# A four-layer graph network: which columns of edges ScalarE fetches, and in how many parts

## What was changed

ScalarE's columns are every 84th in layers 0, 1 and 3, where they were every 56th in layers 0 and 3 and every 112th in layer 1. That makes 17, 17 and 17 columns, where there were 26, 14 and 27. In layers 0 and 3 each comes in six parts, of 24 or 16 rows, over six steps, where it came in four of 32; layer 1 had six already. The first part is fetched seven steps ahead of use in all three layers. Layer 1 looks up 14 columns of each 112 (196 in all, where there were 182); layers 0 and 3 keep 13 of 112 (169 and 182), two of them at other places. What is left is GpSimd's: 1353, 1324 and 1338 columns, where there were 1344, 1341 and 1328.

```diff
-        LOOK_AT = (6, 14, 24, 32, 40, 48, 58, 66, 74, 82, 92, 100, 108)
-        LOOK_PERIOD, N_AT = 8 * HEAD, len(LOOK_AT)
+        OFTEN = (6, 14, 22, 30, 38, 46, 56, 62, 70, 78, 86, 94, 102, 108)
+        LOOK_AT = {0: (6, 14, 22, 32, 40, 48, 58, 66, 74, 84, 92, 100, 108), 1: OFTEN, 3: (6, 14, 22, 32, 40, 48, 58, 66, 74, 84, 92, 100, 108)}
+        LOOK_PERIOD = 8 * HEAD
...
-        ACT_STRIDE, ACT_EVERY, ACT_FIRST, ACT_LEAD = 56, {0: 1, 1: 2, 3: 1}, {0: 2, 1: 1, 3: 1}, {0: 6, 1: 7, 3: 6}
+        ACT_STRIDE, ACT_EVERY, ACT_FIRST, ACT_LEAD = 84, {0: 1, 1: 1, 3: 1}, {0: 1, 1: 1, 3: 1}, {0: 7, 1: 7, 3: 7}
         QUARTERS = [(0, 32), (32, 32), (64, 32), (96, 32)]
-        ACT_PARTS = {0: QUARTERS, 1: [(0, 24), (24, 24), (48, 24), (72, 24), (96, 16), (112, 16)], 3: QUARTERS}
+        SIXTHS = [(0, 24), (24, 24), (48, 24), (72, 24), (96, 16), (112, 16)]
+        ACT_PARTS = {0: SIXTHS, 1: SIXTHS, 3: SIXTHS}
...
-                looks = [LOOK_PERIOD * q + a for q in range(LOOK_FROM[l], PERIODS) for a in LOOK_AT] if l in LOOKING else []
+                looks = [LOOK_PERIOD * q + a for q in range(LOOK_FROM[l], PERIODS) for a in LOOK_AT[l]] if l in LOOKING else []
...
-                    LQ, LW = PERIODS - LOOK_FROM[l], LOOK_WIDE[l]
+                    LQ, LW, N_AT = PERIODS - LOOK_FROM[l], LOOK_WIDE[l], len(LOOK_AT[l])
...
-                            :, LOOK_FROM[l]:, LOOK_AT[k]:LOOK_AT[k] + 1]
+                            :, LOOK_FROM[l]:, LOOK_AT[l][k]:LOOK_AT[l][k] + 1]
```

## The program it belongs to

```python
def layer0(h, e, src, dst, ...):        # attention from node, edge and moment scores
    a = z[src] @ blk[0] + z[dst] @ blk[K] + ex @ w_e + moments
    att = where(a > 0, a, 0.01 * a)
    w = segment_softmax(att, dst)
    return segment_sum(w[:, None] * (z[src] + ez), dst)
def layer1(x, src, dst):                # plain sum
    return segment_sum(x[src], dst)
def layer2(x, ...):                     # gated: attention by src, then a GRU
    ...
def layer3(h, src, dst, W, b):          # attention from source and destination
    e = leaky_relu(concatenate([h[src], h[dst]], -1) @ W.T + b)
    return segment_sum(h[src] * segment_softmax(e, dst), dst)
x = layernorm(x + layer(x))             # four times
```

## The kernel as it stood

| | us |
|---|---|
| median of 3 runs | 11009.31 (11007.14 to 11012.7) |
| profiled execution, its own time | 11019.2 |
| its span in the profile | 11017.5 |
| TensorE matmul busy | 7210.3 (65%) |
| VectorE busy | 7439.1 (68%) |
| ScalarE busy | 2820.3 (26%) |
| GpSimd busy | 7568.9 (69%) |
| "ACTq L1231" in the chain that ended last | 9% of the span |

### Its profile

One profiled execution on the slowest core, in us unless ns is written; L12 is line 12 of the kernel. 1 busy time (PEld: TensorE's weight loads), 2 busy tenths in 40 slices (PEclk: granted clock), 3 DMA queues, 4 the chain that ended last, 5 costly groups with the idle time before them and its releaser, 6 DMA issues. The chain is left out here.

```text
span 11017.5 us, 168623 instructions
## 1 busy us (share of the span) xinstructions
PE 7210.3 (65%) x38560; PEld 4608.3 (42%) x38560; DVE 7439.1 (68%) x16481; ACT 2820.3 (26%) x4042; POOL 7568.9 (69%) x7803
## 2 busy tenths in 40 slices
PE   3222343333699999569999923667666549888893
PEld 2211232333354444235555512555555435555442
DVE  9999989886666666555555523777777656666665
ACT  1166555553111111112222210111111221111111
POOL 0177777777676666477777777777777667766664
PEclk9555555555899999779999966888888769999996
DMA  6011111012222222222222222333333212222221
GB/s 226 12 15 15 14 14 15 8 14 53 60 59 55 57 57 56 57 51 63 60 59 60 59 50 60 88 88 89 89 88 89 58 29 59 59 55 56 56 56 45
DMA packets 731351, 620.84 MB, mean 56 GB/s; under 512 B 507361, under 2 KB 564858, under 8 KB 729316
## 3 DMA queue, kind: packets, MB, share of 16 engines
q0 software_dynamic: 249184, 216.31, 13.2%
q1 hardware_dynamic: 415041, 228.29, 7.4%
q10 hardware_dynamic: 66112, 165.46, 3.9%
HBM read 304.53 MB, written 304.83 MB: 55 GB/s over the span
## 5 line engine op out<-in xcount | busy, mean ns | idle before, releaser
L1407 POOL DMA_INDIRECT l_rows<-table,l_sources x3973 | 3775.8, 950 | 1466.6 <-issue 1169.8
L704 POOL DMA_INDIRECT e_rows<-in_rec,base x1472 | 1519.2, 1032 | 951.6 <-DMA base<-sid 501.2
L1407 POOL DMA_INDIRECT l_pair<-table,l_slab x1545 | 1479.1, 957 | 478.0 <-issue 457.8
L1890 PE MATMUL banks<-got,e_raw 128*128 128x390 bf16 (+1 forms) x5824 | 1523.4, 343 | 1.6 <-DVE e_raw L1601 1.6
L1890 PE MATMUL banks<-got,X 128*128 128x390 bf16 (+1 forms) x5408 | 1479.1, 355 | 1.5 <-DVE X L1601 1.5
L1890 PE MATMUL banks<-got,l_hots 128*128 128x384 bf16 (+1 forms) x5824 | 1451.2, 330 | 0.0
L874 PE MATMUL banks<-marks 125*128 125x98 bf16 x3200 | 623.1, 366 | 1265.0 <-DVE marks L856 1265.0
L1721 DVE TENSOR_TENSOR banks<-l_rows,banks 128x476 f32<-128x476 f32 x448 | 427.8, 1000 | 1210.6 <-ACT banks L1919 1207.2
L1743 DVE TENSOR_TENSOR_SCAN l_totals<-l_factor,banks 128x510 f32<-128x510 f32 (+3 forms) x672 | 752.4, 1161 | 496.8 <-ACT banks L1935 495.6
L874 PEld LDWEIGHTS banks<-marks 125*128 125x128 bf16 x3200 | 459.8, 148 | 1415.9 <-DVE marks L856 1244.1
L1890 PE MATMUL banks<-l_lows,e_raw 128*128 128x390 bf16 (+1 forms) x2912 | 998.1, 343 | 0.0
(11 more groups left out here) (364 smaller groups left out, 12726.3 us busy)
## 6 DMA issues: line engine op xcount, KB each, us to landing
l_rows<-table SPq DMA_DIRECT2D x7680, 0.3 KB
l_rows<-table ACTq DMA_DIRECT2D x6784, 0.3 KB
late_rows<-in_rec SPq DMA_DIRECT2D x4096, 0.1 KB
l_rows<-table,l_sources POOLq DMA_INDIRECT x3973
l_rows<-table SPq DMA_DIRECT2D x3968, 0.2 KB
sums<-l_kept ACTq DMA_DIRECT2D x112, 476.0 KB
sums<-l_kept SPq DMA_DIRECT2D x224, 231.0 KB
sums<-l_kept ACTq DMA_DIRECT2D x112, 462.0 KB
```

The costliest lines, as they stand in the source:

```text
L704: GP.indirect_dma_start(e_rows[:, u, g, :], None, A["rec16"], bass.IndirectOffsetOnAxis(e_ids[:, s * G16 + g:s * G16 + g + 1], 0)).then_in ...
L1407: GP.indirect_dma_start(pair[:, u, g, 0:D] if gated else rows[:, u, g, :], None, table[l], bass.IndirectOffsetOnAxis(at, 0)).then_inc(rows ...
L1890: mm = PE.matmul(bank_of(i)[:, 0:n * LW], hots[:, i % HOT_RING, g, :], third[:, g::LG, :], start=g == 0 and t == 0, stop=g == LG - 1 and t ...
```

## On the chip

Run time went down by 3.5%.

| | before | after |
|---|---|---|
| median, us | 11010.43 | 10631.55 |
| after / before | | 0.9654, 95% interval 0.9638 to 0.9671 |
| span of the profiled execution, us | 11017.5 | 10630.4 |
| layer 0, first look-up to last, us | 1753.4 | 1563.3 |
| layer 1, first look-up to the end of its scan, us | 1632.8 | 1633.3 |

The kernel is 379 us faster by the medians, 387 by the spans; the profiled execution of before ran some 9 us above its median. The four stretches make 388 us. The rest comes to 1 us only as a balance: the first look-up of layer 0, ahead of the steps that the change touches, comes 11 us earlier in the profile after (2792.1 against 2803.0 us), and some 13 us more pass behind layer 1's gather of the ends and behind layer 3's last look-up. Layers 0 and 3 give 190 and 189 us, and layer 1 ten, all of them behind its scan.

What follows compares the result with a forecast made beforehand. ScalarE was taken to pace layers 0 and 3, with GpSimd and SyncE next at about 14.9 us a step; some 360 us there, a little taken off, plus 10 us in layer 1, gave 10,645 us, range 10,590 to 10,730.

Steps and rivals of the forecast that it cites:

- The main cause: Layers 0 and 3: ScalarE's instruction stream paces the scan steps, 16.5 us; the change cuts its need to about 12.7 us.
- The next limit: Layer 3 after the change: GpSimd at 11.95 gathers a step, 1.24 us each, 14.8 us; SyncE level at 14.9 us.
- The sum: Whole kernel: some 360 us from layers 0 and 3, a little taken off, and 10 us from layer 1, giving 10,645 us.
- the 180 a layer: Layers 0 and 3: steps fall from 16.5 to about 14.9 us over 112 steps, some 180 us saved in each.
- the allowance for the four engines: Layers 0 and 3: a little taken off the 360 us because four engines run close to one limit.
- Layer 1: GpSimd loses 17 gathers, 21 us, but 196 look-ups at 8.2 us make 1607 us, close to its 1642; 10 us counted.
- Six parts: Layers 0 and 3: columns spread over six steps give 24 or 16 rows a step; ScalarE needs 13.6 us at most.
- The other side: Something left unchanged paces layers 0 and 3, and layer 1's 14 more look-ups add 115 us: 11,124 us; slower 0.025.

## Afterwards

### Why the prediction was right

**The main cause.** In layers 0 and 3 every step waited for ScalarE, whose stream was full: 32 row fetches at 0.33 us (10.6 us), and 5.7 us of address loads, exponentials, copies and the store, 16.3 to 16.5 us a step. With 17 columns to fetch in each layer in place of 26 and 27, the step of layer 3 fell to 14.9 us, the pace of GpSimd's gathers, and layers 0 and 3 lost 190 and 189 us. Taking 1.83 us of copies off ScalarE, with every row transfer left as it was, gave 292 us by itself (10720.54 us): so ScalarE's instruction time paced the steps, not the transfers. Two look-up columns moved to other places in these layers as well; what that does alone was not run.

**The page of the profile hid it.** ScalarE showed 26% busy, since issuing does not count as busy; the chain of waits and ScalarE's timeline showed it. Issuing one row of 264 bytes took 0.33 us, while its packet kept a DMA engine busy for 0.03 us on average in layer 3 of the trace before; so 32 rows took 10.6 us of a 16.4 us step to issue. The Trainium skill, "DMA: Bandwidth & Descriptors", section "Issuing engines are not separate DMA queues", says that issuing from several engines saves only the time that a sequencer takes to start a transfer, usually small beside the transfer. The first half fits this case, where the time came from ScalarE's issuing and not from the transfers; the second does not hold for these single rows, 0.33 us against 0.03.

**The next limit** was put at GpSimd, 11.95 gathers a step at 1.24 us, with SyncE level with it at 14.9 us. Measured: 801 gathers in 1000 us of layer 3, 67 steps, 14.9 us each; SyncE waited 10 us in that time and needed 52 us a column. With no column left to ScalarE, 34 more gathers made the kernel 35 us slower (10666.82 against 10631.55 us). So GpSimd sets the pace of layer 3, with SyncE hardly behind it; making GpSimd alone faster should win little, which was not run. TensorE was priced too low, at 13.3 us a step from the 48 matmuls of a look-up in one row: in the same 1000 us it was busy for 962, 14.4 us a step. In 1000 us of layer 0 it was busy throughout, and VectorE waited 266 us for its look-ups, so there it is level with GpSimd. That it came out level and not above was not worked out beforehand, and was luck.

**The sum** was 180 us a layer, somewhat less in two for four engines close to one limit, and 10 us in layer 1, 10,645 us in all. Measured 10,631.55, 13 us under it. Layers 0 and 3 gave 379 us in the profiled executions, where 354 had been counted. Most of the 25 lies in the 180 a layer, which took 1.6 us a step: from the first scan to the last, over 112 steps, layer 0 went from 1761 to 1568 us, 1.7 a step, and layer 3 from 1793 to 1608, 1.65. Why layer 0, whose TensorE was full, gained more stays open. The other 6 us are the allowance for the four engines, and it was not needed: even in layer 0 GpSimd kept its 201 gathers in a stretch of 250 us in which TensorE was never idle. Some 13 us more than before passed behind layer 1's gather of the ends and behind layer 3's last look-up, which no term held; that took back part of it.

**Layer 1** gave 10 us, as was forecast, but in a part of the layer that the forecast did not name. I had 196 look-ups at 8.2 us close to GpSimd's time, so that some of its 21 us would stay. In fact TensorE, busy throughout, ended the scan no earlier than it had ended before (1633 us from the first look-up in both), and nothing was gained up to there. The 10 us came right behind it, since GpSimd got its 16 early gathers for layer 2 done ahead of the scan's end rather than behind it: it asked for the ends of the running sums, which it gathers once they are stored, 5.0 us behind the scan, not 14.8. That the size agreed is luck. With the fourteenth look-up alone the kernel took 11005.17 us, ratio 0.9990 (0.9981 to 0.9999), and asked for the ends 5 us behind the scan as well.

**Six parts** were counted as part of the relief, by the most rows that a step has (13.6 us at most). They are worth nothing here: with the columns of after in four parts of 32 the kernel took 10633.26 us, and with six parts at the old columns 11058.83, 47 us more than before. What counts is ScalarE's mean load, which the ring of eight steps levels, and not its fullest step.

**The other side**, that something else paced the layers and layer 1's look-ups would add 115 us, needed steps that do not follow ScalarE. They did follow it, and TensorE found the 116 us for 14 more look-ups. From 4800 to 6400 us it had been busy for 1548 of 1600 us with the 182 (mean granted clock 0.98, where 1.00 is the upper of its two levels); after, it was busy for all 1624 us of the 196 (1.00), 8.29 us a look-up in place of 8.51, and its last look-up ended 8 us ahead of the scan's end in place of 29.

### What to carry to other kernels

An engine that issues many small transfers can be full at 26% busy: add up its timeline over one step, issuing, address loads and all, before its work is called free. When a stage is paced by one engine, price the relief by the next limit, here the gathers at 1.24 us, and look at that engine's rate in a stretch where nothing holds it back. With a ring between producers and consumers, move the mean load; smoothing the parts of it brought nothing here, where a ring of eight steps spanned four loaded steps and two empty ones.

### What the hardware showed

In this case copies by VectorE from one place in SBUF to another stretched GpSimd's gathers. In the kernel with the copies on VectorE, VectorE's copies and GpSimd's gathers of one step:

```profile
9804.91 1.04 DVE L1779 COPY l_kept<-l_totals 128x476 f32<-128x476 f32 x2
```

```profile
9804.29 0.95 POOL L1407 DMA_INDIRECT l_rows<-table,l_sources  x1 [0.30 <-issue]
9805.54 1.24 POOL L1407 DMA_INDIRECT l_rows<-table,l_sources  x1 [0.30 <-issue]
9807.08 0.95 POOL L1407 DMA_INDIRECT l_rows<-table,l_sources  x1 [0.30 <-issue]
```

The gather that begins while the copies run takes 1.24 us and not 0.94; the longest in 500 us took 1.82, where the kernel after, with these copies on ScalarE, had none above 0.97. Of the 1162 gathers from 9000 to 10500 us 93 took over 1 us, and each of them overlapped such a copy; of the 57 that began while one ran, 56 were stretched. The Trainium skill, "SBUF — State Buffer", section "Who interferes with whom", names a port pair that VectorE and GpSimd share, which a copy can hold for its whole length. The trace agrees as far as the delay goes; which port it is no run here shows.
